# Graph attention layers 1 and 2 with each tile of 128 consecutive edges on the partitions

### What does this kernel compute?

```python
def gat_conv(x, src, dst, n, W, att_src, att_dst, bias, concat):
    H, C = att_src.shape
    xp = (x @ W).reshape(n, H, C)
    a_src = jnp.einsum('nhc,hc->nh', xp, att_src)
    a_dst = jnp.einsum('nhc,hc->nh', xp, att_dst)
    e = jax.nn.leaky_relu(a_src[src] + a_dst[dst], NEG_SLOPE)
    m = jax.ops.segment_max(e, dst, num_segments=n)
    ex = jnp.exp(e - m[dst])
    s = jax.ops.segment_sum(ex, dst, num_segments=n)
    alpha = ex / s[dst]
    out = jax.ops.segment_sum(xp[src] * alpha[:, :, None], dst, num_segments=n)
    out = out.reshape(n, H * C) if concat else out.mean(axis=1)
    return out + bias

h = jax.nn.relu(gat_conv(x, src, dst, n, W1, as1, ad1, b1, True))
h = jax.nn.relu(gat_conv(h, src, dst, n, W2, as2, ad2, b2, True))
h = gat_conv(h, src, dst, n, W3, as3, ad3, b3, False)
x = layernorm(x + h)
msg = jax.nn.relu(concat([x[src], x[dst], w]) @ M1 + mb1) @ M2 + mb2
agg = jax.ops.segment_max(msg, dst, num_segments=n)   # 0 for nodes with no edge
x = layernorm(x + jax.nn.relu(concat([x, agg]) @ U1 + c1) @ U2 + c2)
```

### What does the change do?

In both `attend` stages a tile of 128 consecutive edges now lies on the partitions, and a round is eight such tiles. VectorE builds for each tile a 128x128 matrix `same` of 0 and 1 (do two edges share their destination). Denominators are products of `same` with the exponentials. The weighed source rows and the weighed self rows are multiplied with `same` and summed by TensorE, which leaves the result already transposed for the next product. For the maxima the logits of a round (32 rows of 128 edges) are transposed, scanned forward and backward on VectorE, and transposed back. In layer 2 one more product per tile spreads the destination's logits. The self multiplication moves from GpSimd to VectorE.

`dense` now projects each group of rows with W1A by itself, stores them as `table_1` and transposes them for layer 2; `attend` 1 gathers the projected rows and projects only the destinations' rows. Each of the two `attend` stages does the node update of one group a round. The states of the slots are no longer stored for these layers. The seams now run over tile ends (392 wide) and write their rows with eight indirect stores; `hold_logits` is gone, and `weigh_edges` gets the logits with the rows of each destination (144 wide instead of 128). `prepare` and `number_rows` build and turn the index rows that this needs.

The core of the diff (removed lines of `attend` can be seen in the kernel above):

```diff
                 def times_w1(i, it, c, u, n):
                     pe.wait_ge(took_x, n)
-                    nc.tensor.matmul(pb[i][:, :], K["W1"], fa[i][:, :], start=True, stop=True).then_inc(hidden, 1)
+                    for t in range(G):
+                        ins = nc.tensor.matmul(wide[i][:, t // 2, t % 2, :], fa[i][:, t * P:(t + 1) * P], K["W1A"][:, :],
+                                               start=True, stop=True)
+                    ins.then_inc(rows1, 1)
+                def turn_h1(i, it, c, u, n):
+                    pe.wait_ge(took_rows1, n)
+                    for t in range(G):
+                        ins = nc.tensor.transpose(pb[i][:, t * P:(t + 1) * P], r1[c][i][:, t, 0:P], K["ident"][:, :])
+                    ins.then_inc(turned_h1, 1)
...
                     run(turn_x, front, f)
+                    run(times_w2, back, b)
+                    run(times_w1, front, f)
                     run(turn_h2, back, b)
-                    run(times_w1, front, f)
+                    run(turn_h1, front, f)
                     run(times_w3, back, b)
-                    run(times_w2, front, f)
...
+                def take_rows1(i, it, c, u, n):
+                    act.wait_ge(r1_free, n)
+                    act.wait_ge(rows1, n)
...
                     run(take_x, front, f)
+                    run(take_rows2, back, b)
+                    run(take_rows1, front, f)
                     run(take_h2, back, b)
                     run(take_h1, front, f)
                     run(take_root, front, p)
-                    run(take_rows2, front, f)
...
-                def weigh_self(n):
-                    i, c = n % LAP, n % 2
                     if n >= LAP:
-                        g.wait_ge(st_stored[i], n // LAP * 16)
-                        g.wait_ge(h_done, (n - LAP) * 2 + 2)
-                    if not own_layer:
-                        g.wait_ge(d_in[i], n // LAP * 16 + 16)
-                    g.wait_ge(expd, n + 1)
-                    own = dp_rows[c][:, :, 0:P] if own_layer else D[i][:, :, :]
-                    nc.gpsimd.tensor_tensor(o[i][:, :, 0:P].rearrange("p t (h c) -> p t h c", h=H),
-                                            own.rearrange("p t (h c) -> p t h c", h=H),
-                                            wt[c][:, 1, :, :].rearrange("p h t -> p t h").unsqueeze(3).to_broadcast([P, R, H, C]),
-                                            ALU.mult).then_inc(selfed, 1)
-
...
+                    i, c = k % LAP, k % 2
...
+                def spread_logits(n, k, j):
+                    i, c = k % LAP, k % 2
+                    pe.wait_ge(built, n + 1)
+                    if later(n, 1):
+                        pe.wait_ge(q_done, n)
+                    for t in range(R):
+                        ins = nc.tensor.matmul(pL[:, t, :], same[i][:, t, :], ml[c][:, t, :], start=True, stop=True)
+                    ins.then_inc(spread, 1)
+                def turn_q(n, k, j):
+                    pe.wait_ge(q_done, n + 1)
+                    nc.tensor.transpose(pq[:, 0:P], q[:, :], K["ident"][:, :]).then_inc(q_turned, 1)
+                def turn_peak(n, k, j):
+                    pe.wait_ge(peaked, n + 1)
+                    nc.tensor.transpose(pq[:, P:2 * P], peak[:, :], K["ident"][:, :]).then_inc(peak_turned, 1)
+                def denominators(n, k, j):
+                    i, c = k % LAP, k % 2
+                    pe.wait_ge(expd, n + 1)
+                    for t in range(R):
+                        ins = nc.tensor.matmul(pd[:, t * H:(t + 1) * H], same[i][:, t, :], w[c][:, 0, :, t], start=True, stop=True)
+                    ins.then_inc(dens, 1)
+                def mix(n, k, j, b):
+                    i, c = k % LAP, k % 2
+                    pe.wait_ge(msg_done, n + 1)
+                    if later(n, 1):
+                        pe.wait_ge(took_h, n * 2 + (b - 1))
+                    for t in range(G):
+                        at_t = b * G + t
+                        nc.tensor.matmul(pX[b][:, t * P:(t + 1) * P], msg[c][:, at_t, :], same[i][:, at_t, :], start=True, stop=False)
+                        ins = nc.tensor.matmul(pX[b][:, t * P:(t + 1) * P], own[c][:, at_t, :], same[i][:, at_t, :], start=False, stop=True)
+                    ins.then_inc(mixed, 1)
                 def multiply(n, k, j, b):
                     pe.wait_ge(took_h, n * 2 + (b + 1))
...
+                    if first and not (isinstance(n, int) and n + 3 >= ITERS):
+                        pe.wait_ge(took_p, n * 2 + (7 + b))
+                    elif later(n, 1) or b > 0:
+                        pe.wait_ge(took_r, n * 2 + b)
+                    if first:
+                        add_wide_bias(nc, K, pW, 1)
+                    for t in range(G):
+                        ins = nc.tensor.matmul(wide(pW)[:, t // 2, t % 2, :], hT[b][:, t * P:(t + 1) * P], W_next[:, :],
+                                               start=not first, stop=not first or t % 2 == 1)
+                    ins.then_inc(rows_done, 1)
...
                 def slot(j, k):
...
+                    at_lap(lambda n, k, j: mix(n, k, j, 0), j, k, 3)
+                    if first:
+                        at_lap(lambda n, k, j: turn_in(n, k, j, 0), j, k)
+                    for u in groups:
                         at_lap(lambda n, k, j: turn_x1(n, k, j, u), j, k)
+                    at_lap(turn_q, j, k, 1)
+                    if first:
+                        at_lap(lambda n, k, j: project(n, k, j, 0), j, k)
+                    at_lap(lambda n, k, j: mix(n, k, j, 1), j, k, 3)
+                    if first:
+                        at_lap(lambda n, k, j: turn_in(n, k, j, 1), j, k)
+                    at_lap(turn_peak, j, k, 1)
+                    for u in groups:
+                        at_lap(lambda n, k, j: times_u1(n, k, j, u), j, k)
+                    at_lap(lambda n, k, j: multiply(n, k, j, 0), j, k, 3)
+                    if not first:
+                        at_lap(spread_logits, j, k)
+                    at_lap(denominators, j, k, 1)
+                    if first:
+                        at_lap(lambda n, k, j: project(n, k, j, 1), j, k)
                     at_lap(lambda n, k, j: multiply(n, k, j, 1), j, k, 3)
...
+                    for u in groups:
                         at_lap(lambda n, k, j: times_u2(n, k, j, u), j, k)
...
+                laps(pe, slot, 3)
...
                     c = k % 2
+                    act.wait_ge(shifted, n + 1)
+                    nc.scalar.activation(flat(w[c][:, :, :, :]), flat(dd[c][:, :, :, :]), ACT.Exp).then_inc(expd, 1)
+                def rectify(n, k, j, b):
+                    act.wait_ge(mixed, n * 2 + (b + 1))
+                    nc.scalar.activation(K["num"][:, :, cols(n, b * G, G)].rearrange("p s t -> p t s"),
+                                         pX[b][:, :].rearrange("p (t s) -> p t s", t=G)[:, :, ::P - 1], ACT.Copy)
+                    if later(n, 1):
+                        act.wait_ge(rows_done, n * 2 + (b - 1))
+                    if first:
+                        nc.scalar.activation(hT[b][:, :], pX[b][:, :], ACT.Relu, bias=K["b1"][:, :]).then_inc(took_h, 1)
+                    else:
+                        nc.scalar.activation(hT[b][:, :], pX[b][:, :], ACT.Relu).then_inc(took_h, 1)
...
+                    at_lap(lambda n, k, j: rectify(n, k, j, 0), j, k, 3)
+                    if first:
+                        at_lap(lambda n, k, j: take_dT(n, k, j, 0), j, k)
+                    for u in groups:
+                        at_lap(lambda n, k, j: take_x1(n, k, j, u), j, k)
+                    if first:
+                        at_lap(lambda n, k, j: take_projections(n, k, j, 0), j, k)
+                    at_lap(lambda n, k, j: rectify(n, k, j, 1), j, k, 3)
+                    if first:
+                        at_lap(lambda n, k, j: take_dT(n, k, j, 1), j, k)
+                    for u in groups:
+                        at_lap(lambda n, k, j: take_u(n, k, j, u), j, k)
+                    at_lap(lambda n, k, j: take_rows(n, k, j, 0), j, k, 3)
+                    at_lap(exponentials, j, k, 1)
+                    if first:
+                        at_lap(lambda n, k, j: take_projections(n, k, j, 1), j, k)
+                    for u in groups:
+                        at_lap(lambda n, k, j: take_root(n, k, j, u), j, k, 1)
+                    at_lap(lambda n, k, j: take_rows(n, k, j, 1), j, k, 3)
+                    for u in groups:
+                        at_lap(lambda n, k, j: norm(n, k, j, u), j, k, 2)
...
+                def build_same(n, k, j):
                     i, c = k % LAP, k % 2
...
+                    if later(n, LAP):
+                        v.wait_ge(mixed, n * 2 - (2 * LAP - 2))
+                    v.wait_ge(ids_in[c], turns(j, k, 2) * 16 + 16)
+                    nc.vector.tensor_tensor(same[i][:, :, :], ids[c][:, :].rearrange("p (t e) -> p t e", t=R),
```

(125 more changed lines are left out.)

855 lines of the change are left out of this document (371 added, 484 removed).

### Where does the old version spend its time?

The page is one execution under the profiler, slowest core; times in us unless marked ns, Lnnn a source line. Parts: engine busy times, 40 slices in busy tenths (PEclk is TensorE's granted clock), DMA queues, the critical chain, the costliest instruction groups (busy, mean ns, idle before and its releaser), DMA issues. The chain is left out here.

```text
span 5652.2 us, 95076 instructions
## 1 busy us (share of the span) xinstructions
PE 4033.3 (71%) x23816; PEld 3174.5 (56%) x24052; DVE 3837.0 (68%) x12427; ACT 2640.6 (47%) x5256; POOL 3661.1 (65%) x3252
## 2 busy tenths in 40 slices
PE   3578899846777745666666355545999979888886
PEld 3466677736666634454444244435999965444443
DVE  4355567637788877888788677777776656555564
ACT  2244455525555535555555355443666643333332
POOL 2366677768888838666665276634666657777776
PEclk9798899979888866656666678777999989999998
DMA  8988877743344424444444377763666533332331
GB/s 118 170 269 275 273 241 225 223 132 121 128 141 140 140 76 161 163 152 157 161 152 153 111 236 232 221 187 107 185 183 186 176 127 100 96 95 92 96 96 61
DMA packets 733547, 898.70 MB, mean 159 GB/s; under 512 B 190427, under 2 KB 444909, under 8 KB 733196
## 3 DMA queue, kind: packets, MB, share of 16 engines
q1 hardware_dynamic: 544572, 738.60, 41.6%
q0 software_dynamic: 88256, 154.86, 9.9%
q10 hardware_dynamic: 100368, 1.61, 2.1%
HBM read 421.93 MB, written 480.56 MB: 160 GB/s over the span
## 5 line engine op out<-in xcount | busy, mean ns | idle before, releaser
L799 POOL DMA_INDIRECT a_src<-table,k_gsrc_i x392 | 547.7, 1397 | 203.6 <-issue 106.1
L1796 POOL TENSOR_TENSOR c_z<-c_sd,c_al 128x512 f32<-128x512 f32 x392 | 437.6, 1148 | 371.6 <-DMA c_x<-slot_x 185.4
L799 POOL DMA_INDIRECT a_src<-x_and_row,k_src_i x392 | 562.9, 1436 | 112.8 <-issue 112.4
L480 POOL DMA_INDIRECT d_xd<-in_x,k_dst_i x392 | 371.1, 947 | 353.2 <-DMA slot_x<-d_xd 192.8
L1464 POOL DMA_INDIRECT w_src<-table,k_gsrc_i x392 | 377.7, 963 | 173.1 <-issue 103.0
L2066 POOL DMA_INDIRECT out_rows<-e_fin,k_first_i x392 | 386.9, 987 | 125.6 <-issue 124.4
L485 POOL DMA_INDIRECT x_and_row<-k_slot,k_mapped_i x392 | 383.2, 977 | 130.8 <-issue 130.8
L2059 POOL DMA_INDIRECT e_src<-table,k_gsrc_i x392 | 383.1, 977 | 119.5 <-issue 118.5
L1818 PE MATMUL c_pm<-k_W,c_zT 128*128 128x128 f32 x3136 | 419.2, 277 | 0.0
L1818 PEld LDWEIGHTS c_pm<-k_W,c_zT 128*128 128x128 f32 x3136 | 386.8, 194 | 0.0
L1856 ACT ACTIVATE c_zT<-c_pz 128x512 f32<-128x512 f32 x392 | 233.6, 596 | 284.4 <-PE c_pz L1809 284.4
(11 more groups left out here) (428 smaller groups left out, 12278.3 us busy)
## 6 DMA issues: line engine op xcount, KB each, us to landing
table<-d_r SPq DMA_DIRECT2D x196, 288.0 KB
table<-a_r SPq DMA_DIRECT2D x98, 576.0 KB, 4.3
slot_state<-a_o SPq DMA_DIRECT2D x98, 544.0 KB, 2.9
d_xin<-in_x SPq DMA_DIRECT2D x196, 256.0 KB
x_and_row<-d_xin SPq DMA_DIRECT2D x196, 256.0 KB, 4.7
table<-d_x SPq DMA_DIRECT2D x196, 256.0 KB
slot_x<-d_xd SPq DMA_DIRECT2D x49, 512.0 KB, 2.8
a_dst<-slot_x SPq DMA_DIRECT2D x49, 512.0 KB
```

What stands on the lines that cost most here:

```text
L480: g.indirect_dma_start(xd[i][:, t, :], None, A["x"][:, :], bass.IndirectOffsetOnAxis(ap=K["dst_i"][:, n * MG + t:n * MG + t + 1], axis=0)) ...
L799: g.indirect_dma_start(S[i][:, t, :], None, rows[:, :], bass.IndirectOffsetOnAxis(ap=idx[:, col:col + 1], axis=0)).then_inc(arrived[i][b], 16)
L1796: nc.gpsimd.tensor_tensor(z[b][t][:, :, :], sd[i][:, t, :].unsqueeze(1).to_broadcast([P, H, P]), al[b][:, t, :].unsqueeze(2).to_broadcast( ...
```

### What were the times without the change?

| | |
|---|---|
| time, median of 3 runs | 5645.84 us (5645.49 to 5648.09) |
| the profiled execution | 5654.03 us, its span 5652.2 us |
| busy over the span | PE 4033.3 us (71%), DVE 3837.0 us (68%), ACT 2640.6 us (47%), POOL 3661.1 us (65%) |
| mean granted TensorE clock | 0.838 |
| DMA | 898.70 MB, mean 159 GB/s |

### What was predicted before the run?

The prediction took TensorE to become the bound of both attention stages, its order adding waits. It summed 5646 + 74 (rounds) + 55 (dense, preparation, weighing) = 5775 us and predicted 5770 us, range 5560 to 5930 us.

### Did it help?

New time over old: 1.0091, so slower.

The changed kernel takes 5699.03 us (median of 4 runs, 5697.48 to 5700.89) against 5646.97 us (4 runs, 5645.49 to 5653.41). The ratio is 1.0091, 95% interval 1.0079 to 1.0103: 52 us slower. On a second chip the same two kernels took 5695.34 us and 5655.14 us, ratio 1.0079 (1.0052 to 1.0106).

What follows compares the result with a forecast made beforehand.

Steps and rivals of the forecast that it cites:

- TensorE becomes the bound of both stages: Both attention stages: added transposes and products load TensorE until it bounds the rounds, about 16 us in layer 1, 14 in layer 2.
- 1.5 us for the logits behind the residual: Attention rounds: TensorE waits 1.5 us for logits that stand behind the residual.
- 2 us for the exponentials behind row copies and a table load of 1283 ns: Attention rounds: TensorE waits 2 us for exponentials that stand behind row copies and a table load.
- Layer 1 was forecast at 20.0 us a round: Layer-1 attention stage: a round takes 20.0 us after the change, against 15.8 us read before it.
- 16 us of products at the upper clock: Layer-1 round: 14 transposes, 44 products, one 512-wide product and biases take TensorE about 16 us.
- A product was priced at 0.27 us: TensorE in both attention stages: a product costs 0.27 us at full clock, a transpose 0.15 us.
- The clock was expected to stay near 0.9: TensorE: its clock should stay near 0.9 after the change.
- Layer 2 was forecast at 17.1 us a round: Layer-2 attention stage: a round takes 17.1 us after the change, with 6 transposes and 44 products, about 14 us.
- The round of layer 2 before was read as 19.8 us: Layer-2 attention before the change: 400 GpSimd instructions in 880 us were read as 19.8 us a round.
- 74 us more, as forecast: Both attention stages together: 49 x 37.1 = 1818 us against 1744 us, 74 us more than before.
- the term for dense: Dense stage: 15 us more, since its map writes hide much of TensorE's added work.
- The smaller terms: Other stages: 15 us more for the preparation, 25 us for wider copies and held logits in weighing, nothing for the seams.

### Why was the prediction right in its direction and too high by 71 us?

The main cause of the slowdown is that the node update became dearer than the attention became cheaper. Read from runs with and without the update, a pair of rounds (one of layer 1, one of layer 2) of attention alone went from 15.9 + 15.4 = 31.3 us to 16.3 + 11.9 = 28.2 us. The two groups of the update in that pair went from 5.3 us to 4.7 + 5.2 = 9.9 us. Over 49 pairs that is -152 us and +225 us. Before, the update sat in layer-2 rounds in which VectorE was busy for 81%, GpSimd for 66% and TensorE idle for 37% of the time; now it stands in the in-order stream of the engine that bounds the round, and in layer 1 it also brings a table load ahead of the exponentials: with the update left out there, TensorE's wait for them was 0.92 us instead of 2.34 us.

The two stages as wholes, with their filling and emptying, became 59 us longer, the preparation, the weighing and the seams 65 us longer, dense 61 us shorter and the last stages 16 us shorter: 46 us between the two traces, 52 us between the medians.

The order of the products is a second cause that suffices alone. With one projection moved ahead of the denominators and the update left in place, the layer-1 round lost 3.0 us, 147 us over 49 rounds, nearly three times the slowdown. The two causes overlap, since the moved products fill the wait that the update's table load lengthens; no run made both changes, so their shares cannot be told apart.

Point by point:

- That TensorE becomes the bound of both stages was right. In layer 1 it is busy for 79% of the time, but what ends its rounds is its order: moving one projection ahead of the denominators, with no work taken away, cut the round from 21.0 to 17.9 us and made the kernel faster than before (5601.55 us against 5692.9 us on one chip).
- In layer 1 the waits were named and nearly sized: 1.5 us for the logits behind the residual (measured up to 1.3 us), 2 us for the exponentials behind row copies and a table load of 1283 ns (measured 2.34 us). The Trainium skill, in "ScalarE: Activation LUTs", section "What ACT_TABLE_LOAD costs", gives about 1283 ns for the load; the trace agrees (1.28 us). The section adds a drain of about 1380 ns to every switch; there the measurement differs: with the update left out, and the load with it, the exponential started 0.52 us after the copy ahead of it instead of 1.94 us, so the switch cost 1.42 us in all.
- Layer 1 was forecast at 20.0 us a round and took 21.1 us. The terms given were 16 us of products at the upper clock and 3.5 us of waits, which make 19.5 us; measured were 16.8 us of work and 4.3 us of waits, with 0.8 us for the copy of a projection that the forecast does not name. That 16 us came near was luck in part. A product was priced at 0.27 us, a quarter of the listed 1.09 us for four, but in a row they start 0.22 us apart:

```profile
1802.90 0.38 PE L1062 MATMUL a_pX<-a_same,a_msg 128*128 128x128 f32 x2
1803.12 0.39 PE L1063 MATMUL a_pX<-a_same,a_own 128*128 128x128 f32 x2
```

Added up from such distances at the upper clock, in this timeline and in that of a run with eight products more, whose result nobody reads, in the place of the wait for the exponentials, the round's other work is about 13 us (an estimate). The clock was expected to stay near 0.9 but stood in no term; it was 0.82 and filled the rest. In the run with the eight useless products the clock was 0.95 and the round 1.9 us shorter.

- Layer 2 was forecast at 17.1 us a round and took 17.0 us. Its terms, 14 us of products and the same 3.5 us of waits, make 17.5 us; measured were 14.3 us of work at a clock of 0.86 and 2.7 us of waits, of which those for the exponentials were 0.7 us a round and not 2 us. The price of a product was as much too high here as in layer 1, so that this forecast hit was luck in part too.
- The round of layer 2 before was read as 19.8 us, by counting GpSimd's instructions in a window that began with the stage, where GpSimd gathers ahead for several rounds (24 gathers before its first multiplication); between 48 starts it is 20.7 us. That this error and the one on layer 1 cancel was luck: the rounds cost 49 x (38.1 - 36.6) = 74 us more, as forecast. Filling and emptying the four-round pipeline of the stages took back 16 us (both stages together +58.6 us).
- The step that failed is the term for dense, the stage that projects all nodes and writes their tables. The prediction added 15 us, because TensorE gets more products there and GpSimd's map writes hide much of them. The stage became 61 us shorter on the first chip and 54 us on the second. The 76 us between +15 and -61 are more than the whole error of 71 us. The part ahead of the map writes, in which GpSimd gathers, shrank by 58 us (from 725.1 - 51.4 = 673.7 us to 693.0 - 77.0 = 616.0 us); the map writes to the end of the stage stayed (525.1 and 521.5 us), so they did hide the added products. The prediction looked at TensorE's work and not at the stores and waits that paced the first part.
- The smaller terms: 15 us were forecast for the preparation, measured +26; 25 us for the weighing, +21; none for the seams, +18. Combine and message, which the diff leaves alone but for a row offset, became 16 us shorter, and no run shows why.

What paced dense is shown only in part. ScalarE's waits there, before the change, between 250 and 715 us (in all us, times, longest us):

```profile
ACT d_r L623 <- SPq L526: 214.5, 42, 12.4
```

and after it, between 250 and 685 us:

```profile
ACT d_r L768 <- SPq L650: 131.6, 46, 9.9
```

The waits of the DMA queue's own engine, SyncE (SPq), for stores to land, over the same stretches, before:

```profile
SPq L530 <- DMA table<-d_x: 134.7, 77, 3.7
SPq L526 <- DMA table<-d_r: 70.9, 75, 8.9
```

and after:

```profile
SPq L650 <- DMA table<-d_r: 95.9, 75, 5.7
SPq L658 <- DMA table<-d_x: 10.1, 9, 2.0
```

Windows over the same stretches (columns: us, busy us of PE, PEld, DVE, ACT and POOL with their counts, clock, DMA share, GB/s), before:

```profile
250.00:715.00 465.00, 372.20 (x2331) 291.57 (x2332) 257.66 (x1148) 214.55 (x408) 293.16 (x310) 0.89 0.89 268
```

and after:

```profile
250.00:685.00 435.00, 387.61 (x3139) 358.73 (x3138) 264.71 (x1177) 256.91 (x489) 298.64 (x314) 0.96 0.99 295
```

The DMA share rose from 0.89 to 0.99: the stage fills the DMA engines better. Two reorderings of the diff can have done it. The copy of layer 2's rows waits until the store of the same buffer has landed; the change moved that copy and its product half a turn later in the order, and ScalarE's wait shrank. And SyncE, which issues the loads of x and the stores of the rows and node states in order, had issued the store of the node states (`table<-d_x`) shortly before it waited for it to land, which held up the issues behind for 134.7 us; the change issues that store first, with the other issues between it and its wait, and 10.1 us are left. That either order is the cause is argued from these rows; neither was tried alone, nor was the other shape of the stored rows (544 bytes in place of 512), so the cause stays open.

What was tried and fell is another difference: the load of the next x waited for a store before and no longer does. With that wait put back the part ahead of the map writes took 670.6 us on a chip with its DMA engines full (share 1.04), where the changed kernel with another order in layer 1 took 670.6 us too, and 613.4 us on another, where the changed kernel's is 612.7 to 616 us on two chips like it.

### What carries over to other kernels?

Before moving work into a stage, find the engine that will bound it after the change, and price each rider there: the update cost 2.7 us in a round bound elsewhere and 4.7 to 5.2 us in a round bound by TensorE. When an engine works in order, write its round down with what each step waits for; independent work belongs in front of a wait, and here one exchange was worth 3.0 us of 21.0. Read a round's length from the starts of one instruction over many rounds, and ask of every stage that a diff reorders what paces it, the queue that issues its transfers included, also where only work is added.

### What did the runs show of the hardware that was not expected?

TensorE's clock fell without any wait. In layer 2 with the update left out TensorE is busy for 447.44 of 450 us, and its clock is 0.78:

```profile
2400.00:2850.00 450.00, 447.44 (x3072) 440.68 (x3071) 266.04 (x708) 107.61 (x337) 318.64 (x306) 0.78 0.68 189
```

The timeline of a round of that kernel:

```profile
2609.06 1.09 PE L1075 MATMUL a_pW<-k_IA,a_hT 128*128 128x136 f32 x8
2610.21 1.95 PE L1037 MATMUL a_pL<-a_ml,a_same 128*128 128x8 f32 x16
2612.02 1.93 PE L1052 MATMUL a_pd<-a_w,a_same 128*128 128x4 f32 x16
2613.81 1.91 PE L1075 MATMUL a_pW<-k_IA,a_hT 128*128 128x136 f32 x8
2615.51 0.64 PE L1062 MATMUL a_pX<-a_same,a_msg 128*128 128x128 f32 x2
```

and its windows of 1 us (the third number from the end is the clock):

```profile
2613.00:2614.00 1.00, 1.00 (x10) 1.00 (x10) 0.34 (x2) 0.00 (x0) 0.58 (x1) 1.00 0.00 0
2614.00:2615.00 1.00, 1.00 (x6) 1.00 (x6) 0.64 (x4) 0.00 (x0) 0.55 (x2) 0.54 0.00 0
2615.00:2616.00 1.00, 1.00 (x7) 1.00 (x6) 0.61 (x4) 0.19 (x1) 0.76 (x1) 0.50 0.29 74
```

The clock falls to the lower level right after 16 products of 8 and 4 columns, which cost about as much as wide ones (1.95 us and 1.93 us for eight each, against 1.09 us for four of 136 columns). In the rounds before and after this one it falls while the last of the 16 run. No run here took the narrow products away alone, so why it falls stays open. The Trainium skill, in "TensorE: Matmul & The Clock Gate", section "Why this matters for your kernels", ties such a drop in the middle of a kernel to idle gaps between bursts of products; here there is no gap, and the measurement decides.

GpSimd's gathers in layer 1 took 951 ns on average after the change against 1436 ns before, with the same number of rows and rows of 560 instead of 528 bytes. What else ran on VectorE and GpSimd changed as well, so no cause is shown.
